# A two-layer graph network on one core: 22 dense groups instead of 21, the flag carried by additions, codes loaded three pairs ahead

**Profile.** How to read it: one execution, slowest core, us unless ns; L and a number is a source line. 1 busy time by engine, 2 the same in 40 slices (tenths; PEclk the granted TensorE clock), 3 DMA queues, 4 the chain that set the end, 5 groups by cost and what they waited for, 6 DMA issues and landing times.

```text
span 5232.4 us, 127298 instructions
## 1 busy us (share of the span) xinstructions
PE 4432.4 (85%) x31712; PEld 3285.9 (63%) x31712; DVE 4591.7 (88%) x16293; ACT 3454.9 (66%) x12013; POOL 3829.0 (73%) x3917
## 2 busy tenths in 40 slices
PE   6579999999999999999667888888888888888886
PEld 5356666766666666666455666666666666666664
DVE  6888898988999889897578999999999999999997
ACT  5667777777777777776445666666666666666663
POOL 6777777777777777777717777777777777777774
PEclk9589999999999999999889999999999999999998
DMA  7778888888888788888755556656556655555556
GB/s 250 232 230 260 267 262 269 266 256 260 267 260 270 248 264 262 254 264 283 249 164 142 142 141 143 142 141 142 142 140 144 143 141 142 141 140 140 143 141 167
DMA packets 840070, 1053.68 MB, mean 201 GB/s; under 512 B 140569, under 2 KB 629181, under 8 KB 838845
## 3 DMA queue, kind: packets, MB, share of 16 engines
q1 hardware_dynamic: 706323, 784.94, 50.2%
q0 software_dynamic: 123392, 256.90, 19.3%
q10 hardware_dynamic: 9642, 3.71, 0.3%
HBM read 983.90 MB, written 61.12 MB: 200 GB/s over the span
## 4 chain that ended last, share of the span: by engine, by line
POOL 39%; issue 13%; DVE 3%; PE 2%; DMA 1%; ACT 0%; DVEq 0%; SPq 0%; ACTq 0%; POOLq 0%
POOL G L601 39%; PE PS L1127 0%; DVE OHF L1228 0%; DMA HTB<-ini 0%; DMA out<-OWF 0%; DVE ST L1217 0%; DMA OWF<-in_x 0%; DMA G<-t,IDX 0%; DVE G L1681 0%; DMA YN<-rows 0%; PE PS L1118 0%; SPq L320 0%; PE PS L935 0%; DVE CDST L1342 0%; DVE ACC L1527 0%
## 5 line engine op out<-in xcount | busy, mean ns | idle before, releaser
L601 POOL DMA_INDIRECT G<-t,IDX x3840 | 3727.8, 971 | 1204.6 <-issue 1168.2
L741 ACT ACTIVATE OHF<-PS 128x384 bf16<-128x384 f32 x2058 | 1008.7, 490 | 390.7 <-PE PS L972 359.2
L984 PE MATMUL PS<-CDST,OHF 128*128 128x256 bf16 x6174 | 1018.8, 274 | 70.0 <-DVE CDST L1342 38.4
L833 ACT ACTIVATE ST<-PS,MV 128x1 f32<-128x1 f32 x2058 | 533.3, 259 | 628.4 <-DVE BB L1803 312.9
L1118 PE MATMUL PS<-HTB,NX 128*128 128x129 f32 x4116 | 853.9, 290 | 11.8 <-DVE NX L1789 9.9
L1118 PEld LDWEIGHTS PS<-HTB,NX 128*128 128x128 f32 x4116 | 762.3, 196 | 159.9 <-issue 59.9
L984 PEld LDWEIGHTS PS<-CDST,OHF 128*128 128x128 bf16 x6174 | 599.0, 98 | 394.1 <-ACT OHF L741 82.4
L852 ACT ACTIVATE OWF<-PS,ST 128x128 f32<-128x128 f32 x2058 | 736.0, 358 | 0.2
L1127 PE MATMUL PS<-CDST,OWF 128*128 128x256 f32 x1648 | 570.3, 429 | 173.8 <-ACT OWF L852 127.1
L844 ACT ACTIVATE ST<-ST,BASE 128x1 f32<-128x1 f32 x2058 | 587.1, 285 | 2.4
L1342 DVE TENSOR_SCALAR CDST<-IO,BASE 128x256 bf16<-128x256 int16 x2058 | 566.5, 301 | 18.4 <-PE PS L984 18.0
(11 more groups left out here) (237 smaller groups left out, 8143.6 us busy)
## 6 DMA issues: line engine op xcount, KB each, us to landing
HTB<-t SPq DMA_DIRECT2D x1029, 132.0 KB
HTB<-t0s SPq DMA_DIRECT2D x344, 384.0 KB
OWF<-t0s SPq DMA_DIRECT2D x343, 384.0 KB
NX<-t0s SPq DMA_DIRECT2D x342, 384.0 KB
YN<-rows SPq DMA_DIRECT2D x1029, 64.0 KB
NX<-rows SPq DMA_DIRECT2D x1029, 64.0 KB
G<-t,IDX POOLq DMA_INDIRECT x3840
t0s<-HTB SPq DMA_DIRECT2D x25, 384.0 KB
```

Of the source, the lines that this page charges most:

```text
L601: eng.indirect_dma_start(out=G[:, k:k + width], out_offset=None, in_=table, in_offset=bass.IndirectOffsetOnAxis(ap=at, axis=0)).then_inc(s ...
L741: eng.activation(X0[:, k % KX, :, :].rearrange("p n w -> p (n w)"), PS[:, cell_bank(k), 0:384], ACT.Identity).then_inc(q_ev, 1)
L833: eng.activation(TH1[:, k % KW1:k % KW1 + 1], cell_slot(k)[:, D:D + 1], ACT.Tanh, bias=PDE[:, g % 2, b:b + 1]).then_inc(d_th, 1)
L984: ins = eng.matmul(PS[:, 4, 0:DW], X0[:, k % KX, n, :], CD0[:, k % KD, :], start=b == 0 and n == 0, stop=b == NB - 1 and n == 2)
```

**Old kernel.**

- time, median of 3 runs: 5220.41 us (5220.31 to 5223.92)
- the profiled execution's own time: 5234.26 us
- its span: 5232.4 us
- mean granted TensorE clock: 0.951
- TensorE busy: 4432.4 us (85%)
- VectorE busy: 4591.7 us (88%)
- ScalarE busy: 3454.9 us (66%)
- GpSimd busy: 3829.0 us (73%)
- indirect gathers of GpSimd, both layers: 3840, 971 ns each

**Task.**

```python
deg = jnp.maximum(segment_sum(ones, dst, 12500), 1.0); d = deg ** (-0.5)
# layer 1: the message is chosen by the edge's type
h = relu(layernorm(x))
msg = where(type == 0, h[src] @ W_data.T + b_data, h[src] @ W_control.T + b_control)
x = x + relu(segment_sum(msg, dst) + h @ W_self.T + b_self)
# layer 2: the message is weighted by a gate
h = relu(layernorm(x))
g = tanh((h @ w_dst)[dst] + (h @ w_src)[src] + b)
yn = tanh(edge_weight * yes + (1 - edge_weight) * no)
x = x + segment_sum(h[src] * ((g + yn) * 0.5 * d[dst] * d[src])[:, None], dst)
```

**Change tried.** The dense part becomes 22 groups (21 of 62 columns and one of 58), 1,360 columns; 1,856 columns a layer are left to gather, in 232 items. Layer 2's one-hots of targets stay as they were. Wiping and restarting ACC after layer 1 (one scaling of each part over all 12,672 columns, then 14 loads of `ini` and 14 additions) is done chunk by chunk during the last group's cells: SyncE loads a chunk, ScalarE scales it by SLOW0, VectorE computes part 0 x FB0 + chunk, and part 1 x FB0. Additions that come after a chunk's restart, and all of layer 2's, multiply the new term by FB0, so layer 2's own scaling of ACC goes. The chunks' two buffers lie in YN. Codes are asked for three pairs of cells ahead of the table rows; before, they were asked for just before them.

```diff
-RUNS = ((20, 62), (1, 56))
+RUNS = ((21, 62), (1, 58))
+LEAD = 3
+LOADAT = [8, 10] + [12 + 5 * n // 2 for n in range(2, NB // CB)]
+SCALEAT = [(NG - 1) * NB + 20 + 5 * n for n in range(NB // CB)]
+FIXAT = [(NG - 1) * NB + 26 + 5 * n for n in range(NB // CB)]
...
+            def rows_ahead0(c):
+                g, part = c // NH, c % NH
+                if c >= RT:
+                    eng.wait_ge(q_ot, (c - RT) // 2 + 1)
+                if part == 0:
+                    eng.wait_ge(q_rs, 16 * (g + 1))
+                code_rows(RB0[:, c % RT, :], g, 0, part, q_rb[c // 2 % 3])
+
+            for c in range(LEAD):
+                rows_ahead0(c)
             for c in range(NG * NH):
                 g, part = c // NH, c % NH
                 if c >= RT:
                     eng.wait_ge(q_ga, (c - RT + 1) * HB)
-                if part == 0:
-                    eng.wait_ge(q_rs, 16 * (g + 1))
-                code_rows(RB0[:, c % RT, :], g, 0, part, q_rb[c // 2 % 3])
                 b = part * HB
                 eng.dma_start(TC[c % RT].rearrange("p b c w -> p b (c w)"), t0parts[:, b:b + HB, :])\
                    .then_inc(q_tc[c % RT], 16)
+                if c + LEAD < NG * NH:
+                    rows_ahead0(c + LEAD)
...
+                if g == NG - 1 and part in LOADAT:
...
+                    eng.dma_start(INB[n % 2], ini[:, n * CB * 128:(n + 1) * CB * 128]).then_inc(x_l[n % 2], 16)
...
+            def restart_part(n):
...
+                eng.activation(INB[n % 2], INB[n % 2], ACT.Identity, scale=SLOW0[:, 0:1]).then_inc(x_a, 1)
...
-            eng.activation(ACC[:, 1, :], ACC[:, 1, :], ACT.Identity, scale=FB0[:, 0:1])
...
+            def restart(c, zadds):
+                both = ACC[:, :, c * CB * 128:(c + 1) * CB * 128]
...
+                eng.scalar_tensor_tensor(both[:, 0, :], both[:, 0, :], FB0[:, 0:1], INB[c % 2],
+                                         ALU.mult, ALU.add).then_inc(s_fix, 1)
+                eng.tensor_scalar(both[:, 1, :], both[:, 1, :], FB0[:, 0:1], None, ALU.mult).then_inc(s_fix, 1)
...
-            link(eng.tensor_scalar(ACC[:, 0, :], ACC[:, 0, :], FB0[:, 0:1], None, ALU.mult))
-            for c in range(NC):
-                eng.wait_ge(x_l[c % 3], 16 * (units(c % 3) + c // 3 + 1))
-                at = ACC[:, 0, c * CB * 128:(c + 1) * CB * 128]
-                eng.scalar_tensor_tensor(at, INB[c % 3], SLOW0[:, 0:1], at, ALU.mult, ALU.add).then_inc(s_fix, 1)
...
-                    eng.tensor_tensor(to, to, PS[:, s % 2, D + q * W:D + (q + 1) * W], ALU.add).then_inc(m_ib, 1)
+                    eng.scalar_tensor_tensor(to, PS[:, s % 2, D + q * W:D + (q + 1) * W], FB0[:, 0:1], to,
+                                             ALU.mult, ALU.add).then_inc(m_ib, 1)
...
-            link(eng.tensor_scalar(ACC[:, 0, :], ACC[:, 0, :], FB0[:, 0:1], None, ALU.mult))
```

More of the change, by code:

```diff
@@ L255, in gnn_program @@
         YNB = JK[:, 0, 0:TB]
-        INB = [HTB[:, n, :, :].rearrange("p c d -> p (c d)") for n in range(2)] + [OHF[:, 1024:1024 + CB * 128]]
+        INB = [YN[:, n * CB * 128:(n + 1) * CB * 128] for n in range(2)]
         YB = [blocks(OHF[:, 0:CB * 256], 256), blocks(OWF[:, 0:CB * 256], 256)]
@@ L473, in _ @@
                     weights(g + 2)
+                if g == NG - 1 and part in LOADAT:
+                    n = LOADAT.index(part)
+                    if n == 0:
+                        eng.wait_ge(s_ini, 16 * NC)
+                        eng.wait_ge(q_gf, 2 * NG)
+                    if n >= 2:
+                        eng.wait_ge(s_fix, 2 * (n - 1))
+                    eng.dma_start(INB[n % 2], ini[:, n * CB * 128:(n + 1) * CB * 128]).then_inc(x_l[n % 2], 16)
                 if part == 7:
@@ L478, in _ @@
             eng.wait_ge(r_sum, SM)
+            eng.wait_ge(s_fix, 2 * NC)
             eng.dma_start(YN[:, 0:T], ew).then_inc(q_ew, 16)
-            eng.wait_ge(s_ini, 16 * NC)
             eng.wait_ge(q_ap, NG * NB)
-            for c in range(NC):
-                if c >= 3:
-                    eng.wait_ge(s_fix, c - 2)
-                eng.dma_start(INB[c % 3], ini[:, c * CB * 128:(c + 1) * CB * 128]).then_inc(x_l[c % 3], 16)
             def x_load(c):
@@ L512, in table, with rows_ahead1 @@
                 eng.dma_start(TABS[:, g % 2, NB:TW], tabs[g]).then_inc(d_tb, 16)
+            def rows_ahead1(c):
+                if c >= RT:
+                    eng.wait_ge(q_ot, NQUAD + (c - RT) // 2 + 1)
+                code_rows(RB1[:, c % RT, :], c // NH, 1, c % NH, q_rb[c // 2 % 3])
             table(0)
+            for c in range(LEAD):
+                rows_ahead1(c)
             for c in range(NG * NH):
@@ L518, in _ @@
                     eng.wait_ge(d_ga, (c - RT + 1) * HB)
-                code_rows(RB1[:, c % RT, :], g, 1, part, q_rb[c // 2 % 3])
                 b = part * HB
                 eng.dma_start(TC1[c % RT], t1cells[:, b:b + HB, :]).then_inc(q_tc[c % RT], 16)
+                if c + LEAD < NG * NH:
+                    rows_ahead1(c + LEAD)
                 if c == 1:
@@ L742, in evacuate @@
                                ACT.Identity).then_inc(q_ev, 1)
+            def restart_part(n):
+                if n == 0:
+                    eng.wait_ge(s_p0, 1)
+                eng.wait_ge(x_l[n % 2], 16 * (units(n % 2) + n // 2 + 1))
+                eng.activation(INB[n % 2], INB[n % 2], ACT.Identity, scale=SLOW0[:, 0:1]).then_inc(x_a, 1)
             def strips_out(s):
@@ L775, in _ @@
                         evacuate(CELL[s] + i)
+                        if CELL[s] + i in SCALEAT:
+                            restart_part(SCALEAT.index(CELL[s] + i))
                     t = TILE[s] + i
@@ L791, in _ @@
                 chunk_dma(eng, XB[c], x, c, True, a_x[c])
-            eng.wait_ge(s_p0, 1)
-            eng.wait_ge(m_ib, 2 * (SM + NCT))
-            eng.activation(ACC[:, 1, :], ACC[:, 1, :], ACT.Identity, scale=FB0[:, 0:1])
             eng.wait_ge(q_ew, 16 * (NG + 1))
@@ L1309, in item_add @@
                     eng.wait_ge(q_z, zadds)
+                if fixed[0] and q == 0:
+                    eng.wait_ge(s_fix, 2 * fixed[0])
                 if v == 0:
@@ L1315, in item_add @@
                     got = PS[:, s % 2, D + (4 + q) * W:D + (5 + q) * W]
-                eng.tensor_tensor(to, to, got, ALU.add).then_inc(m_ib, 1)
+                added[0] = n + q + 1
+                if fixed[0]:
+                    eng.scalar_tensor_tensor(to, got, FB0[:, 0:1], to, ALU.mult, ALU.add).then_inc(m_ib, 1)
+                else:
+                    eng.tensor_tensor(to, to, got, ALU.add).then_inc(m_ib, 1)
             def group_add(g, items):
@@ L1324, in group_add @@
                 to = ACC[:, 0, bass.ds(at, DW)]
-                eng.tensor_tensor(to, to, PS[:, 4, 0:DW], ALU.add).then_inc(q_z, 1)
+                if fixed[0]:
+                    eng.wait_ge(s_fix, 2 * fixed[0])
+                    eng.scalar_tensor_tensor(to, PS[:, 4, 0:DW], FB0[:, 0:1], to, ALU.mult, ALU.add).then_inc(q_z, 1)
+                else:
+                    eng.tensor_tensor(to, to, PS[:, 4, 0:DW], ALU.add).then_inc(q_z, 1)
+            def restart(c, zadds):
+                both = ACC[:, :, c * CB * 128:(c + 1) * CB * 128]
+                eng.wait_ge(m_ib, added[0])
+                eng.wait_ge(q_z, zadds)
+                eng.wait_ge(x_a, 2 * NH + c + 1)
+                eng.scalar_tensor_tensor(both[:, 0, :], both[:, 0, :], FB0[:, 0:1], INB[c % 2],
+                                         ALU.mult, ALU.add).then_inc(s_fix, 1)
+                eng.tensor_scalar(both[:, 1, :], both[:, 1, :], FB0[:, 0:1], None, ALU.mult).then_inc(s_fix, 1)
+                fixed[0] = c + 1
             def quad_hots(u):
@@ L1463, in add @@
                     item_add(s, 1, CNTS[s] * TG, 2 * item(s) + 2, q, zadds)
+            fixed, added = [0], [0]
             done = 0
@@ L1482, in _ @@
                         cell_hots(k)
+                        if k in FIXAT:
+                            restart(FIXAT.index(k), done)
                     if i == LATE and s >= ENDS[2] and s in ENDS:
@@ L1522, in _ @@
             eng.wait_ge(q_z, NG)
-            link(eng.tensor_scalar(ACC[:, 0, :], ACC[:, 0, :], FB0[:, 0:1], None, ALU.mult))
-            for c in range(NC):
-                eng.wait_ge(x_l[c % 3], 16 * (units(c % 3) + c // 3 + 1))
-                at = ACC[:, 0, c * CB * 128:(c + 1) * CB * 128]
-                eng.scalar_tensor_tensor(at, INB[c % 3], SLOW0[:, 0:1], at, ALU.mult, ALU.add).then_inc(s_fix, 1)
-            eng.wait_ge(s_fix, NC)
-            eng.wait_ge(s_yt, 1)
+            eng.wait_ge(m_ib, 2 * (SM + NCT))
             SOPS = (7, 8)
@@ L1863, in _ @@
             eng.wait_ge(q_z, 2 * NG)
-            link(eng.tensor_scalar(ACC[:, 0, :], ACC[:, 0, :], FB0[:, 0:1], None, ALU.mult))
+            eng.wait_ge(m_ib, 2 * (2 * SM + NCT))
             sums(1, passes0(eng))
```

**Effect.** The kernel now needs 0.77% less time.

| | before | after |
|---|---|---|
| median | 5220.44 us (4 runs, 5220.31 to 5223.92) | 5182.70 us (4 runs, 5172.24 to 5190.37) |
| ratio, 95% interval | | 0.9923 [0.9911, 0.9936] |
| the profiled execution's own time; its span | 5234.26; 5232.4 us | 5190.37; 5187.9 us |
| TensorE, VectorE busy | 85%, 88% | 88%, 91% |
| gathers | 3840 | 3712, 972 ns each |

The change makes the kernel 38 us, or 0.8%, faster. The time lies in the range that was forecast, but the gain is a little less than half of the 79 us that were forecast.

The account below looks back on a forecast made before the run. GpSimd's unbroken gathers were taken to bound both layers, with TensorE and VectorE hardly slower. Layer 1 15, layer 2 35, seam 22 and end 7 made about 79 us less: 5,142 us, 5,070 to 5,215 us 8 times in 10.

Parts of the forecast that it names:

- The bound moves away from GpSimd in both layers: Both layers: GpSimd's time falls by 3.3%, VectorE or TensorE gets 3 to 4% more work, so GpSimd stops being the bound.
- Layer 1, 15 us less: Layer 1: earlier codes remove much of VectorE's 74 us of waits, but TensorE needs 98 to 99% of the old time.
- The path to "slower": Whole kernel: TensorE and VectorE already set layer 1's pace; layer 1 3% (70 us), layer 2 1% longer, about 5,280 us; chance 0.12.
- Layer 2, 35 us less: Layer 2: VectorE's 0.92 grows to 0.945; with short waits the stage ends near 0.985 of before, 35 us less.
- The seam, 34 us less and 12 us given back for the restart: Between the layers: 34 us of scaling, loads and additions leave the chain, the last group stretches some 12: 22 us less.
- the end, 7 us: End of layer 2: another scaling of ACC, 7 us, goes.

**Why the prediction was right in direction and range, and twice too large.**

The main cause of the outcome: taking 64 gathers from each layer took some 162 us of work from GpSimd, but with 8.4% more cells beside each item of gathers the other engines set the pace, so the two layers gave only 25 us of it. Another 33 us came from the seam between the layers and the scaling at the end, and 15 us were lost in stages that the forecast had left out; the profiled executions differ by 44 us (the medians by 38). With an eighth fewer gathers still, the changed kernel's layers got only 7 and 6 us shorter: the gathers no longer bind.

- **The bound moves away from GpSimd in both layers.** Right. GpSimd, which in the layers' main stretches waited less than 1 us for anything but issue, now waits for TensorE to free slots, 50 us in 1,500 of layer 1 and 25 us in 2,000 of layer 2.
- **Layer 1, 15 us less, because VectorE no longer waits for codes and TensorE becomes the limit.** From the first cell to the last it took 2254.2 us instead of 2270.0, and this includes the work of restarting the sums, which was forecast as 12 us against the seam. Taken together, layer 1 and seam were forecast at 37 us less and measured at 42. That layer 1 alone comes so near to its 15 us may be luck, since the profiled execution before took 14 us longer than the median of its runs. That asking for codes earlier makes the gain possible fits, and it was worth more than forecast: with 22 groups and nothing else of the change, layer 1 took 2352 us, with VectorE still waiting for codes 86 us in 1,500, and the kernel 5304.8 us, 1.4% slower than before. That TensorE is the limit in layer 1 was half right: products cut to half their targets shortened layer 1 by 32 us, VectorE with fewer one-hots to write by 18 us. The two stand close together. The Trainium skill's page "Perfetto Trace Analysis", section "Identifying Performance Opportunities", says that the busy share is a fair measure of how near VectorE is to its limit, but that matmul busy time is no good measure for the matrix engine. The trace agrees: TensorE was 97% busy in layer 1, yet with its busy time cut by 452 us over the run, layer 1 gave only 32 us.
- **The path to "slower".** What the prediction named there (TensorE and VectorE already set layer 1's pace, layer 1 gets 3% and layer 2 1% longer, 5,280 us) is thus what the group alone does to layer 1, which got 3.6% longer; layer 2 got 28 us shorter. The 8.7% more cells per gathered item on that path are 8.4%, as 4.8% more cells stand beside 3.3% fewer items.
- **Layer 2, 35 us less, because VectorE's work grows to 0.945 of the old stage.** This is the step that failed: it measured 9.5. The mechanism was right, since with every second one-hot mostly left out VectorE lost 8 points of busy share and the layer 65 us. But the sum held only the cells' part of VectorE's new work. The additions that carry the flag also got longer, 249 instead of 186 ns, 464 times in layer 2: 29 us on the engine that binds, a term that the prediction put at nothing. With plain additions there and the scaling put back, layer 2 took 2389 us, 33 us less than before the change, close to the forecast, and the kernel 5158.5 us, ratio 0.986: 0.6% below the changed kernel's own ratio. Saving a 7 us scaling at the end was bought with 23 us of layer 2.
- **The seam, 34 us less and 12 us given back for the restart, and the end, 7 us.** The seam, from layer 1's last cell to the last section's products, shrank from 35.4 to 9.4 us, the end from 12.1 to 5.2. The restart's instructions on VectorE took 26 us, where 23 were forecast; by how much they stretch the last group was not measured.
- **Left out of the sum.** Up to the first cell the profiled execution lost 9.4 us and between the layers 6.1. Four kernels made from the changed one, with the same code in these stages, reach the first cell at 326.6 to 328.1 us, 2 to 3 us later than before, and need 116.9 to 123.1 us between the layers, where before it was 118.6. So part of this belongs to the one execution that was profiled, which took 8 us longer than the median of its runs, and the rest was not followed.

The profiled executions fall 34.5 us short of the forecast: 25.5 are layer 2's and 15.5 the two stages left out, while layer 1 and the seam together gave 4.8 more than forecast, and the output, which was left out too, 1.8.

The parts do not add up one by one. The 22nd group alone is 1.4% slower, everything but the group 0.3% faster (0.9968), both together 0.8% faster. With 21 groups the earlier codes bring nothing to layer 1 (2279 us), because TensorE then waits for gathered rows 102 us in 1,500; with 22 groups and late codes, the cells fall behind, and GpSimd waits 139 us in 1,500 for slots.

**What to carry to other kernels.**

Where two engines run almost level, as here, moving work from one to the other can pay only for the gap between them; look at how long the relieved engine waits afterwards, and at what has to become faster on the other side for the move to pay. Before folding a small step into many short instructions, multiply the longer instruction by its count and ask whether its engine binds: 63 ns times 464, 29 us, outweighed one pass of 7 us. Test a bundle of changes in parts, since here one part alone made the kernel slower, another was worth little, and a third cost time unseen inside a gain.

**What the runs showed of the hardware.**

Multiplying an addend by a one-column operand on VectorE added a time that did not grow with the columns: with 32 columns 249 instead of 186 ns, with 256 columns 474 instead of 411, 63 ns in both cases. The rows of the 256 columns, before and after (min/median/max in ns):

```profile
L1830 DVE TENSOR_TENSOR ACC<-ACC,PS x21: 403/411/420, 2874.8 to 5171.6; 128x256 f32 x21
...
L1879 DVE SCALAR_TENSOR_TENSOR ACC<-PS,FB,ACC x22: 468/474/484, 2840.1 to 5135.8; 128x256 f32 x22
```

From 32 to 256 columns both forms take 225 ns longer, about 1.0 ns a column. Carried on to no columns, the rows leave an estimated 154 ns for the plain form (186 less 32) and 217 ns for the other; both read PSUM here. The Trainium skill's page "Perfetto Trace Analysis", section "Optimizing Scalar/DVE Operations", says that VectorE's operations bear an overhead per instruction that depends on the memory, about 125 ns of busy time on PSUM, and about twice that in profiled latency. The trace agrees that there is such a fixed part; its 154 and 217 ns lie between the page's 125 and an estimated 250 by the page's factor of two.

When the products that apply a cell were halved, TensorE's busy share in 500 us of layer 2 fell from 86% to 75%, and the granted clock of the stretch from 0.98 to 0.92 of full speed; with plain additions and whole products, on the same chip as the halved ones, it was 0.98.
